# First attention: who multiplies the probabilities of the third and fourth head by their inverse row sums

## What was changed

The products of heads 2 and 3 go from GpSimd's list, where they stood at the start of a step, to VectorE's, where they stand right behind the reciprocals of these heads, at the end of the step before. They have a semaphore of their own, for which TensorE's transposes and the next reciprocals wait. Heads 0 and 1 stay on GpSimd.

```diff
--- before.py
+++ after.py
@@ -559,7 +559,8 @@
 
         s_rot1, s_rot2, s_rot, s_dlo = (tally(n, steps) for n in ("rot1", "rot2", "rot", "dlo"))
         s_krot1, s_krot2, s_krot, s_glo, s_kglo = (tally(n, spans) for n in ("krot1", "krot2", "krot", "glo", "kglo"))
-        s_norm = tally("norm", heads)
+        s_norm = tally("norm", [x for x in heads if x[1] < 2])
+        s_normv = tally("normv", [x for x in heads if x[1] >= 2])
 
         def t_bank(*key):
             return b_t[t_turn[key] % 2]
@@ -728,8 +729,6 @@
                 po.wait_ge(s_con[4].sem, 16)
                 for s in STEPS:
                     k, r = part(s)
-                    if has(s):
-                        normalise(s, (2, 3))
                     if r == 2:
                         split_gates(k)
                     if has(s + 2):
@@ -834,7 +833,8 @@
 
                 def turn_probs(s, h):
                     c = s % TPB
-                    pe.wait_ge(s_norm.sem, s_norm.at(s, h))
+                    by = s_norm if h < 2 else s_normv
+                    pe.wait_ge(by.sem, by.at(s, h))
                     if c > 0:
                         bank = t_bank("p", s, h)
                         pe.wait_ge(*t_free("p", s, h))
@@ -1182,8 +1182,15 @@
 
                 def row_sums(n, pair):
                     ve.wait_ge(s_exp.sem, s_exp.at(n, pair[1]))
-                    ve.wait_ge(s_norm.sem, s_norm.at(n - 1, pair[1]))
+                    by = s_norm if pair[0] == 0 else s_normv
+                    ve.wait_ge(by.sem, by.at(n - 1, pair[1]))
                     ve.reciprocal(ri[:, pair[0]:pair[1] + 1], rs[:, pair[0]:pair[1] + 1]).then_inc(s_ri.sem)
+
+                def normalise(n, pair):
+                    ve.wait_ge(s_ri.sem, s_ri.at(n, pair[0]))
+                    for h in pair:
+                        ve.tensor_scalar(prob[:, h, 0:wide(n)], prob[:, h, 0:wide(n)], ri[:, h:h + 1], None,
+                                         ALU.mult).then_inc(s_normv.sem)
 
                 def linear(n):
                     ve.wait_ge(s_lin.sem, s_lin.at(n))
@@ -1295,6 +1302,7 @@
                         gated_queries(s + 2)
                     if has(s + 1):
                         row_sums(s + 1, (2, 3))
+                        normalise(s + 1, (2, 3))
                     if r == 3:
                         turn_keys(k)
                     for x in pieces_of(s):
```

## What the kernel has to compute

```python
scores = jnp.einsum('bqhd,bkhd->bhqk', sq, sk) * scale
scores = jnp.where(causal[None, None], scores, jnp.finfo(scores.dtype).min)
attn = jax.nn.softmax(scores, axis=-1)
y = jnp.einsum('bhqk,bkhd->bqhd', attn, sv)
o = 0.5 * y + 0.5 * o_gla
o = o.reshape(b, n, H * D).astype(hidden_states.dtype)
return o @ Wo
```

## Where the time went without the edit

| | |
|---|---|
| median of 3 runs | 3223.39 us (3218.75 to 3226.65) |
| the profiled execution | 3227.39 us, span 3225.6 us |
| mean granted TensorE clock | 0.947 |
| busy over the span | PE 2833.6, DVE 1862.8, ACT 1389.3, POOL 707.6 us |
| 400 to 700 us (within the first attention) | PE 249.93, DVE 175.04, ACT 154.47, POOL 137.98 us of 300 |
| `prob` times `ri` on POOL (L709) | 256 instructions, 145.4 us, 78.1 to 1317 us of the span |
| POOL idle before L709, for DVE `ri` | 223.9 us |
| POOL idle before L682, for ACT `raw_q` | 249.1 us |

### Its profile

One profiled execution on the slowest core, in us unless ns is written; L12 is line 12 of the kernel. 1 busy time (PEld: TensorE's weight loads), 2 busy tenths in 40 slices (PEclk: granted clock), 3 DMA queues, 4 the chain that ended last, 5 costly groups with the idle time before them and its releaser, 6 DMA issues. The chain is left out here.

```text
span 3225.6 us, 44701 instructions
## 1 busy us (share of the span) xinstructions
PE 2833.6 (88%) x15405; PEld 2395.9 (74%) x15405; DVE 1862.8 (58%) x3808; ACT 1389.3 (43%) x3377; POOL 707.6 (22%) x660
## 2 busy tenths in 40 slices
PE   4778888888888888579968899999999999998999
PEld 3567667766776677468856788888888888886887
DVE  4666555555555565553435676667666666665442
ACT  3555455545445554542323444444444444443331
POOL 1344445444444454100012120101010101000000
PEclk8889999989998999779988999999999999998999
DMA  4112211111111110220020130202010101002000
GB/s 147 66 46 68 70 59 60 66 66 60 66 66 66 59 60 14 108 108 1 1 63 1 28 71 1 53 1 53 14 40 21 34 21 33 1 1 96 26 14 27
DMA packets 73007, 149.46 MB, mean 46 GB/s; under 512 B 6304, under 2 KB 39632, under 8 KB 72528
## 3 DMA queue, kind: packets, MB, share of 16 engines
q1 hardware_dynamic: 72784, 146.59, 14.6%
HBM read 125.33 MB, written 21.23 MB: 45 GB/s over the span
## 5 line engine op out<-in xcount | busy, mean ns | idle before, releaser
L1593 ACT ACTIVATE ab_prob<-psum,ab_ng 128x512 f32<-128x512 f32 x256 | 176.3, 689 | 220.5 <-DVE ab_ng L1687 217.1
L1180 DVE TENSOR_REDUCE aa_mx<-psum 128x2 f32<-128x256 f32 (+3 forms) x128 | 105.4, 823 | 224.7 <-PE psum L84 224.7
L1021 ACT ACTIVATE aa_prob<-psum,aa_mx 128x128 f32<-128x128 f32 (+3 forms) x256 | 132.6, 523 | 223.8 <-DVE aa_mx L1180 214.0
L1599 ACT ACTIVATE ab_pt_hi<-psum 128x512 fp32r<-128x512 f32 x256 | 139.3, 596 | 186.6 <-PE psum L1479 186.3
L84 PE MATMUL psum<-ab_xt_hi,ab_w_hi 128*128 128x512 f32 x512 | 206.0, 402 | 13.6 <-issue 4.9
L84 PE MATMUL psum<-aa_wq_hi,aa_xs 128*128 128x512 f32 x512 | 207.2, 470 | 0.0
L84 PE MATMUL psum<-ab_xt_hi,ab_w_lo 128*128 128x512 f32 x512 | 205.4, 401 | 0.0
L84 PE MATMUL psum<-ab_xt_lo,ab_w_hi 128*128 128x512 f32 x512 | 203.6, 398 | 0.0
L1414 POOL TENSOR_TENSOR ab_w_lo<-ab_w_raw,ab_w_hi 128x1024 fp32r<-128x1024 f32 x16 | 40.2, 2513 | 735.9 <-ACT ab_w_hi L1569 735.9
L842 PE MATMUL psum<-g_ident,aa_prob 128*128 128x128 f32 x384 | 75.0, 285 | 140.8 <-DVE aa_qt_lo L1170 115.2
L709 POOL TENSOR_SCALAR aa_prob<-aa_prob,aa_ri 128x128 f32<-128x128 f32 (+3 forms) x256 | 145.4, 580 | 223.9 <-DVE aa_ri L1186 223.9
(11 more groups left out here) (249 smaller groups left out, 8871.0 us busy)
## 6 DMA issues: line engine op xcount, KB each, us to landing
aa_xs<-xt_dram SPq DMA_DIRECT2D x112, 512.0 KB, 3.6
w_dram<-wt_a SPq DMA_DIRECT2D x1, 8448.0 KB, 23.5
xt_dram<-aa_xs SPq DMA_DIRECT2D x16, 512.0 KB, 2.9
wt_b<-w_dram SPq DMA_DIRECT2D x9, 768.0 KB, 10.3
qz_raw<-in_w SPq DMA_DIRECT2D x2, 2816.0 KB, 18.5
aa_stage<-in_Wo SPq DMA_DIRECT2D x16, 256.0 KB, 2.7
ab_w_raw<-in_wq_codes SPq DMA_DIRECT2D x8, 512.0 KB, 3.7
ab_w_sc<-in_wq_scales SPq DMA_DIRECT2D x32, 128.0 KB, 6.0
```

What stands on the lines that cost most here:

```text
L1021: ac.activation(prob[:, h, 0:wide(n)], b_sc[:, h % 2, 0:wide(n)], ACT.Exp, bias=mx[:, h:h + 1], accum_out=rs[:, h:h + 1]).then_inc(s_exp.sem)
L1180: ve.tensor_reduce(mx[:, pair[0]:pair[1] + 1], b_sc[:, :, 0:wide(n)], AX_X, ALU.max, negate=True).then_inc(s_mx.sem)
L1593: ac.activation(prob[:, t % 2, :], b_sc[t % 2][:, :], ACT.Exp, bias=ng[:, t:t + 1], scale=SCALE, accum_out=rs[:, t:t + 1]).then_inc(s_exp.sem)
L1599: ac.activation(pt[0][:, :, t * P:(t + 1) * P], b_t[t % 2][:, :].rearrange("p (j t) -> p j t", j=TPB), ACT.Copy).then_inc(s_thi.sem)
```

## A guess before measuring

The prediction took the first attention, about 64 steps of some 19 us, as a loop closed through TensorE. Added delays of 40 us, a quarter hidden, left about 30 us: 3253 us, slower by 0.9%, range 3234 to 3268.

## On the chip

The edit cost 1.7% of the run time.

The kernel became slower: 3275.97 us (3273.13 to 3281.24) against 3221.07 us beside it, a ratio of 1.0172 with a 95% interval of 1.0148 to 1.0196, which is 54.9 us. The prediction was 3253 us.

What follows compares the result with a forecast made beforehand.

Steps and rivals of the forecast that it cites:

- GpSimd's product was hidden: First attention: heads three and four are wanted only after a query projection and two heads of scores, hiding GpSimd's 1.80 us.
- its waits a coincidence of names: First attention: TensorE's 69.0 us put down to GpSimd were taken as coincidence, GpSimd ending at 630.89, `qt_lo` at 630.86.
- The way to the other side: First attention: 30 real GpSimd waits, each 0.7 us shorter, save 21 us, for 3202 us; faster by over 0.3%: chance 0.06.
- the pair of multiplications fits in idle time: VectorE, first attention: at 128 columns the two multiplications fit in 1.41 us of idle time before `o_lo`.
- 40 us of waiting: First attention: 0.6, 0.8 and 1.1 us at 256, 384 and 512 columns, 2.5 us per four steps, times 16.
- a quarter is hidden: First attention: idle time before `o_lo` in some steps, and steps splitting weights, hide a quarter, leaving about 30 us.
- The 512-column pair: VectorE's two multiplications at 512 columns, first attention: estimated from 540 ns for 512 columns, charged 1.1 us.
- The sum: First attention: 2.5 us per four steps, times 16 is 40 us, less a quarter hidden, about 30 us slower.

## Afterwards

### Why the prediction was wrong

The main cause of the measured outcome: the multiplications of the third and fourth head stand on VectorE's list ahead of the low parts for which TensorE waits (`o_lo` and `qt_lo`, and `kt_lo` after a batch's last scores), so TensorE idles 29 us longer in the first attention (212 to 241 us), and the longer waits drop it to half its clock for another 51 us (168 to 219 us). With the multiplications moved behind these low parts and nothing else changed, the kernel took 3215.74 us against 3215.39 us of the kernel before: the loss of 1.7% was gone.

- That GpSimd's product was hidden, its waits a coincidence of names, so that taking it away brings about nothing: right. With the third and fourth head multiplied on neither engine the kernel took 3214.51 us against 3215.39 us. One reading beside it was not: the 69.0 us in 30 waits under GpSimd's name are of weight loads, which run beside the matmuls, and the matmuls' own waits of that name were 24.5 us in 13. These turned into waits for `qt_lo` in the new kernel. The way to the other side, 0.7 us off each of 30 waits, counted with the wrong ones.
- That at 128 columns the pair of multiplications fits in idle time, and at 256, 384 and 512 it delays `qt_lo` one for one: right in its mechanism. At 128 columns VectorE's idle time ahead of `o_lo` shrank from 1.41 to 0.89 us and TensorE did not wait in either kernel. Matched waits grew by 0.58 us at 256 columns (2.36 to 2.94), 0.77 at 384 (1.85 to 2.62) and 0.76 at 512 (0.37 to 1.13). This last one is for `kt_lo`; the wait for `qt_lo` behind it stayed at 0.91 us.
- That of 40 us of waiting a quarter is hidden and 30 us remain: the amount came out right at 29.3 us, in part by luck, as two errors took each other away. The 512-column pair was overpriced, 0.76 us measured for 1.1 charged (its two multiplications took 484 ns each). With the measured 0.58, 0.77 and 0.76 us the sum is 2.1 x 16 = 34 us in place of 40, and only some 5 us of it were hidden in place of 10.
- The sum ended there, and this is the step that failed: it took the time to be TensorE's work as it was plus the added waiting, and put the clock at nothing. TensorE's work did not stay as it was. The same 5572 matmuls took 1039.7 us in place of 1019.6 us, since TensorE was at 1.2 GHz for 51 us more. In these profiles that is 20.1 us, two thirds of the waiting on top of it.
- By the medians the loss is 54.9 us, which leaves about 25 us beside the waiting, 5 more than in the profiles. The profiled execution of the kernel before, at 3227.39 us and a mean clock of 0.947, was slower than its four timed runs. Their clocks are not on record, but in 21 later executions of the same kernel a clock of 0.949 went with 3215 to 3222 us. That is some 328 us at 1.2 GHz over the whole span, where the new kernel's executions, at 0.940, have some 393 us. At the 0.39 us per us of the two profiles these 65 us more are worth 25 us. By this estimate the clock is the whole of what the waiting leaves; no profile shows it directly.
- The kernel before had shown this term. Its granted clock was 0.93 over the stage, and the same kind of step took 21.02 us at clock 0.92 and 19.44 us at 1.00, with 1.64 and 1.66 us of idle time (window, length, busy time of PE, PEld, DVE, ACT, POOL, clock, DMA share, GB/s):

```profile
630.18:651.20 21.02, 19.38 (x108) 16.61 (x109) 8.82 (x22) 7.36 (x26) 7.16 (x10) 0.92 0.33 114
793.04:812.48 19.44, 17.78 (x108) 15.47 (x109) 8.83 (x21) 7.71 (x27) 8.01 (x11) 1.00 0.25 84
```

A change that lengthens waits had to be charged for it.

That the waits lower the clock, and do not merely come with it, was tested: with 16 spare products per four steps put in TensorE's waits, the new kernel went from a ratio of 1.0172 to one of 1.0035, and its time at 1.2 GHz from 219 to 106 us; the kernel before with the same products fell to 3188.57 us, ratio 0.9914, and from 168 to 86 us. The Trainium skill, TensorE: Matmul & The Clock Gate, in the section "What's actually happening", describes such a gate, which halves the clock of an array that has not been busy enough. The trace agrees: every record of the clock in this stage is 0.5 or 1.0. The Trainium skill, on the same page, in the section "Terms", puts the penalty at half of the throttled time. This pair of profiles has 20.1 us for 51 us, or 0.39, probably because part of the time at the lower clock is waiting, which a faster clock does not shorten. Three profiles with the same idle time (211 to 213 us) and 140 to 168 us at the lower clock give 0.47.

What stays open: which length of wait is harmless. A step with a wait of 2.94 us ahead of it kept its clock at 1.00, and one with a wait of 2.62 us ahead of it came down to 0.85; the runs here do not tell what made the difference.

### What to carry to other kernels

When an engine in the middle of a ring gets more work, price its place in the list before its size: the same multiplications cost 55 us ahead of what TensorE waits for and nothing behind it. When TensorE's waits get longer and its granted clock is already below 1 in that stage, add to the waiting a share for the clock; here it was two thirds in the profiles and, with the 25 us that the medians leave, nearly nine tenths. A wait whose named releaser ended within 0.1 us of another candidate can belong to either (here 630.89 us for GpSimd's product and 630.86 us for `qt_lo`), so ask which of the two the waiting instruction needs. And do not add the waits of weight loads to those of the matmuls beside which they run.

### What the runs showed of the hardware

Spare TensorE work in waits pays: some 250 matmuls of 128x512 made the kernel before 0.86% faster, 3215.39 to 3188.57 us.

A multiplication of VectorE took four times as long beside a subtraction of GpSimd. With VectorE's multiplications moved behind the low parts of the first two heads, those of 256 columns stand next to GpSimd's subtraction of the gates. By line and form (columns: count | busy us, mean ns | idle before), moved:

```profile
L1192 DVE TENSOR_SCALAR aa_prob<-aa_prob,aa_ri 128x256 f32<-128x256 f32 x32 | 25.6, 843 | 0.0
L1192 DVE TENSOR_SCALAR aa_prob<-aa_prob,aa_ri 128x512 f32<-128x512 f32 x32 | 14.0, 478 | 0.0
```

and where the change had put them:

```profile
L1192 DVE TENSOR_SCALAR aa_prob<-aa_prob,aa_ri 128x512 f32<-128x512 f32 x32 | 14.1, 484 | 0.6
...
L1192 DVE TENSOR_SCALAR aa_prob<-aa_prob,aa_ri 128x256 f32<-128x256 f32 x32 | 9.9, 351 | 0.6
```

The 256-column form took 843 ns in place of 351, longer than the 512-column form. The mean hides two cases: in 15 of the 16 pairs the first multiplication took 342 to 345 ns and the second 1396 to 1420 ns. In the pair at 827.35 us the second ended only 0.15 us after GpSimd's subtraction (timeline of VectorE, then of GpSimd, then the two multiplications by themselves: duration in ns, least, median and longest):

```profile
827.35 1.68 DVE L1192 TENSOR_SCALAR aa_prob<-aa_prob,aa_ri 128x256 f32<-128x256 f32 x2
829.72 0.96 DVE L1180 TENSOR_REDUCE aa_mx<-psum 128x2 f32<-128x768 f32 x1 [0.69 <-PE psum L84]
```

```profile
827.59 1.29 POOL L721 TENSOR_TENSOR aa_gate_lo<-aa_gl,aa_gate_hi 128x512 fp32r<-128x512 f32 x1 [8.35 <-ACT aa_gate_hi L990]
```

```profile
L1192 DVE TENSOR_SCALAR aa_prob<-aa_prob,aa_ri x2: 345/880/1416, 827.4 to 827.6; 128x256 f32<-128x256 f32 x2
```

The Trainium skill, GPSIMD Engine Reference, section "Specifications", has GpSimd share its SBUF interfaces with VectorE, with contention where VectorE's instruction is in a two-port mode or has two SBUF inputs. The 1416 ns agree with contention there, though no run here varied that alone or shows the mode of this multiplication. It cost nothing in this place, as VectorE went on to wait 0.69 us for TensorE.
